# LoRA products ahead of z, z remainders on GpSimd, half of the thresholds chained, the first output tile in high and low passes

### Which function is being tuned?

```python
# x (64, 32, 512); weight (512, 512); lora_A (64, 512); lora_B (512, 64); 64 levels; W = weights[condition]: (64, 32, 32)
lora_delta = lora_B @ lora_A * (LORA_ALPHA / LORA_RANK)
cb = codebook / jnp.clip(jnp.max(jnp.abs(codebook)), 1e-08)
scale = jnp.exp(scale_log)
wg = (weight + lora_delta).reshape(O, I // GROUP, GROUP)
normalized = wg / scale
thresholds = (cb[:-1] + cb[1:]) * 0.5
idx = jnp.searchsorted(thresholds, normalized, side='left')
quantized = cb[idx]
w = quantized - normalized + normalized
w_q = (w * scale).reshape(O, I)
w_eff = w_q + lora_delta
x = x + x @ w_eff.T
x = x + jnp.einsum('bct,bcd->bdt', x, W)
```

### What was edited?

- The LoRA products all come ahead of the z pairs, the three dummy matmuls behind the pick are gone, and the six at the start multiply ones in place of zeros.
- ScalarE copies pairs 0 to 5 of z out of PSUM into x's own rows, which frees the banks. GpSimd rounds pairs 0 to 2 and subtracts for pairs 0 to 5; ScalarE rounds 3 to 5 from SBUF. Pairs 6 and 7 still use `less_high`.
- GpSimd also places half of the early expert blocks and all of the late ones.
- Of the eight thresholds four are chained: a comparison times what the thresholds above it gave, whose next step ScalarE adds between; one addition takes in all four. Adding the identity moves from GpSimd to VectorE, and normalizing tiles 2 and 3 from ScalarE to VectorE.
- The four products of weight tile 0 run their passes with z_hi first and the z_lo passes later; the products take seven PSUM banks in turn in place of four.

```diff
@@ -32,9 +32,9 @@
 NB = 4
 N_OUT = OC * NB
 WARM_UP = 6
-KEEP_WARM = 3
 HALF_RT = RT // 2
 TURN0_AFTER = 6
+LINKS = 4
...
@@ -42,8 +42,11 @@
 PICK_BANK = 7
 Z_SLOTS = 3
 FIRST_Z_BANK = 2
-OUT_BANKS = (1, 2, 3, 4)
-LAST_BANKS = (6, 7)
+OUT_BANKS = (1, 6, 7, 2, 3, 4, 5)
+
+POOL_ROUNDS = (0, 1, 2)
+POOL_LOW = (0, 1, 2, 3, 4, 5)
+PE_LOW = (6, 7)
...
@@ -181,6 +191,12 @@
 
         def pair(zz, p):
             return zz[:, :, 2 * p * P:2 * (p + 1) * P].rearrange("t g (s n) -> t s g n", s=2)
+
+        def z_rows(p):
+            return x_sb[:, 2 * p:2 * p + 2]
+
+        def z_kept_rows(p):
+            return z_rows(p).rearrange("t s (g n) -> t s g n", g=G)
 
...
             pool.wait_ge(diagonal_ready, 2)
+
+            pool.wait_ge(blocks_clear, 1)
+            pool.wait_ge(pick_turned, 1)
+            for q in (0, 1):
+                nc.gpsimd.tensor_copy(own_block(q, 0), turned_block(q, 0)).then_inc(pool_blocks_ready, 1)
+            pool.wait_ge(late_blocks_clear, 1)
+            for q in range(PB):
+                nc.gpsimd.tensor_copy(own_block(q, HALF_RT), turned_block(q, HALF_RT)).then_inc(late_blocks_ready, 1)
...
-            def complete(u):
-
-                pool.wait_ge(fixed_made, u + 1)
-                own = fixed[:, u, u * P:(u + 1) * P]
-                nc.gpsimd.tensor_tensor(own, own, ident[:], ALU.add).then_inc(identity_added, 1)
-                pool.wait_ge(identity_added, u + 1)
-
+            def round_z(p):
+                pool.wait_ge(z_kept[p], 1)
+                nc.gpsimd.tensor_copy(pair(z_hi, p), z_kept_rows(p)).then_inc(z_hi_ready[p], 1)
+
+            def low_z(p):
+                pool.wait_ge(z_kept[p], 1)
+                pool.wait_ge(z_hi_ready[p], 1)
+                nc.gpsimd.tensor_tensor(pair(z_lo, p), z_kept_rows(p), pair(z_hi, p).bitcast(F32), ALU.subtract
+                                        ).then_inc(z_lo_ready[p], 1)
+
+            pool.wait_ge(late_blocks_ready, PB)
             pool.wait_ge(levels_counted, 1)
             used_levels = pool.value_load(count_i[0:1, 0:1], min_val=1, max_val=L)
             with pool.If(used_levels > SLOTS + 1):
-                for u in range(OC):
-                    complete(u)
-                    search_all(u)
-                    pool.sem_inc(fixed_ready, 1)
+                pool.wait_ge(fixed_made, 1)
+                search_all(0)
+                pool.sem_inc(fixed_ready, 1)
             with pool.If(used_levels <= SLOTS + 1):
                 for u in range(OC):
-                    complete(u)
+                    pool.sem_inc(fixed_ready, 1)
+            for p in POOL_LOW:
+                if p in POOL_ROUNDS:
+                    round_z(p)
+                low_z(p)
+            with pool.If(used_levels > SLOTS + 1):
+                for u in range(1, OC):
+                    pool.wait_ge(fixed_made, u + 1)
+                    search_all(u)
                     pool.sem_inc(fixed_ready, 1)
...
-            def place_blocks(first):
-                for q in (2, 3):
-                    nc.scalar.activation(own_block(q, first), turned_block(q, first), ACT.Copy
-                                         ).then_inc(blocks_ready if first == 0 else late_blocks_ready, 1)
-
             def keep_delta(u):
                 act.wait_ge(lora_ready, u + 1)
                 nc.scalar.activation(delta[:, u], ps[:, LORA_BANKS[u]], ACT.Copy, scale=LORA_SCALE
                                      ).then_inc(delta_ready, 1)
 
             act.wait_ge(blocks_clear, 1)
-            act.wait_ge(late_blocks_clear, 1)
             act.wait_ge(pick_turned, 1)
-            place_blocks(0)
-            keep_delta(0)
-            place_blocks(HALF_RT)
-            for u in range(1, OC):
+            for q in (2, 3):
+                nc.scalar.activation(own_block(q, 0), turned_block(q, 0), ACT.Copy).then_inc(act_blocks_ready, 1)
+            for u in range(OC):
                 keep_delta(u)
 
-            def high_z(p):
+            def z_rows_in_psum(p):
+                return ps[:, z_banks(p)].rearrange("t s (g n) -> t s g n", g=G)
+
+            def keep_z(p):
                 act.wait_ge(z_ready, p + 1)
-                nc.scalar.activation(pair(z_hi, p), ps[:, z_banks(p)].rearrange("t s (g n) -> t s g n", g=G), ACT.Copy
-                                     ).then_inc(z_hi_ready, 1)
+                nc.scalar.activation(z_rows(p), ps[:, z_banks(p)], ACT.Copy).then_inc(z_kept[p], 1)
+
+            def round_z(p):
+                act.wait_ge(z_ready, p + 1)
+                nc.scalar.activation(pair(z_hi, p), z_rows_in_psum(p), ACT.Copy).then_inc(z_hi_ready[p], 1)
+
+            def round_kept_z(p):
+                act.wait_ge(z_kept[p], 1)
+                nc.scalar.activation(pair(z_hi, p), z_kept_rows(p), ACT.Copy).then_inc(z_hi_ready[p], 1)
 
             def low_z(p):
-                act.wait_ge(z_less_hi, p + 1)
-                nc.scalar.activation(pair(z_lo, p), ps[:, z_banks(p)].rearrange("t s (g n) -> t s g n", g=G), ACT.Copy
-                                     ).then_inc(z_lo_ready, 1)
-
-            def normalize(u):
-                act.wait_ge(scaled, 1)
-                act.wait_ge(wg_ready[u], 1)
-                for g in range(G):
-                    group = slice(g * P, (g + 1) * P)
-                    last = nc.scalar.activation(norm[:, u, group], wg[:, u, group], ACT.Copy, scale=rscale[:, u, g:g + 1])
-                last.then_inc(normed[u], 1)
+                act.wait_ge(z_less_hi[p], 1)
+                nc.scalar.activation(pair(z_lo, p), z_rows_in_psum(p), ACT.Copy).then_inc(z_lo_ready[p], 1)
+
+            links = [0]
+
+            def raise_link(i):
+                links[0] += 1
+                act.wait_ge(link_cut, links[0])
+                nc.scalar.activation(raised[:], kept[:], ACT.Identity, bias=top_step[:, i:i + 1]
+                                     ).then_inc(link_raised, 1)
...
-            for p in range(PAIRS):
-                high_z(p)
-                if p > 0:
-                    low_z(p - 1)
-                if p == TURN0_AFTER:
-                    high_m(0)
-            low_z(PAIRS - 1)
-            for n in range(N_OUT - 1):
-                if n % NB == NB - 1:
-                    high_m(n // NB + 1)
-                copy_out(n)
-                if n == 0:
-                    normalize(2)
-                if n == NB:
-                    normalize(3)
+            keep_z(0)
+            act.wait_ge(slots_found, SLOTS)
+            raise_link(1)
+            keep_z(1)
+            raise_link(2)
+            keep_z(2)
+            raise_link(3)
+            keep_z(3)
+            keep_z(4)
+            keep_z(5)
+            round_kept_z(3)
+            high_m(0)
+            round_z(6)
+            raise_link(1)
+            round_z(7)
+            round_kept_z(4)
+            round_kept_z(5)
+            raise_link(2)
+            low_z(6)
+            raise_link(3)
+            low_z(7)
+            copy_out(0)
+            copy_out(1)
+            high_m(1)
+            copy_out(2)
+            copy_out(3)
+            for u in range(1, OC - 1):
+                raise_link(1)
+                raise_link(2)
+                copy_out(u * NB)
+                raise_link(3)
+                copy_out(u * NB + 1)
+                copy_out(u * NB + 2)
+                high_m(u + 1)
+                copy_out(u * NB + 3)
+            for b in range(NB - 1):
+                copy_out((OC - 1) * NB + b)
...
-            def keep_warm(n):
-                for _ in range(n):
-                    nc.tensor.matmul(ps[:, FIRST_Z_BANK, 0:P], warm_w[:], warm_w[:], start=True, stop=True)
-
             pe.wait_ge(warm_ready, 1)
-            keep_warm(WARM_UP)
+            for _ in range(WARM_UP):
+                nc.tensor.matmul(ps[:, FIRST_Z_BANK, 0:P], one_w[:], one_w[:], start=True, stop=True)
 
...
                 if p == 0:
                     pe.wait_ge(blocks_clear, 1)
-                    pe.wait_ge(blocks_ready, PB)
+                    pe.wait_ge(act_blocks_ready, 2)
+                    pe.wait_ge(pool_blocks_ready, 2)
...
                 if p >= Z_SLOTS:
-                    pe.wait_ge(z_lo_ready, p - Z_SLOTS + 1)
+                    pe.wait_ge(z_kept[p - Z_SLOTS], 1)
...
-            def accumulate(dst, u, n_cols, next_u=None):
-                k = 0
-                for mm, zz in ((m_hi, z_lo), (m_hi, z_hi), (m_lo, z_hi)):
-                    if mm is m_lo:
-                        pe.wait_ge(m_lo_ready, u + 1)
-                        if next_u is not None:
-                            turn(next_u)
-                    for g in range(G):
-                        last = nc.tensor.matmul(dst, mm[:, u, g * P:(g + 1) * P], zz[:, g, n_cols],
-                                                start=(k == 0), stop=(k == 3 * G - 1))
-                        k += 1
-                last.then_inc(out_ready, 1)
-
-            def product(n):
-                u, b = n // NB, n % NB
```

(209 more changed lines are left out.)

1 line of the change is left out of this document (removed).

### What does the profiler show before the change?

How to read it: one execution, slowest core, us unless ns; L and a number is a source line. 1 busy time by engine, 2 the same in 40 slices (tenths; PEclk the granted TensorE clock), 3 DMA queues, 4 the chain that set the end, 5 groups by cost and what they waited for, 6 DMA issues and landing times.

```text
span 82.0 us, 1140 instructions
## 1 busy us (share of the span) xinstructions
PE 78.3 (95%) x392; PEld 63.5 (77%) x392; DVE 59.9 (73%) x169; ACT 37.4 (46%) x57; POOL 5.1 (6%) x13
## 2 busy tenths in 40 slices
PE   4999999999999999999999999999999999999960
PEld 4827359569999999888887888888788887888950
DVE  3789999999999970999999999999999703000000
ACT  1906380087888889819522245125022214202230
POOL 4400000003000200004000004000000000000000
PEclk9999999999999999999999999999999999999999
DMA  1699999960000000000333123312311330333051
GB/s 26 201 335 366 403 393 386 384 253 3 0 8 0 0 0 0 0 0 0 128 128 136 45 83 132 128 49 79 128 75 53 128 130 6 128 128 121 7 192 64
DMA packets 5526, 9.90 MB, mean 121 GB/s; under 512 B 656, under 2 KB 944, under 8 KB 5520
## 3 DMA queue, kind: packets, MB, share of 16 engines
q1 hardware_dynamic: 5328, 9.77, 32.7%
q10 hardware_dynamic: 192, 0.06, 0.4%
HBM read 5.63 MB, written 4.19 MB: 120 GB/s over the span
## 4 chain that ended last, share of the span: by engine, by line
PE 95%; ACT 0%; DVE 0%; issue 0%
PE ps L445 54%; PE ps L416 20%; PE ps L399 7%; PE ps L391 5%; PE ps L423 5%; PE ps L468 2%; PE ps L434 2%; ACT x_sb L384 0%; DVE warm_w L506 0%
## 5 line engine op out<-in xcount | busy, mean ns | idle before, releaser
L646 DVE TENSOR_TENSOR acc<-acc,jump 128x512 f32<-128x512 f32 x28 | 19.1, 681 | 0.1
L416 PEld LDWEIGHTS ps<-blocks,x_sb 128*128 128x128 f32 x128 | 16.9, 209 | 2.7 <-issue 2.3
L365 ACT ACTIVATE x_sb<-ps 128x512 f32<-128x512 f32 x15 | 9.0, 598 | 21.2 <-PE ps L445 21.2
L445 PE MATMUL ps<-z_hi,m_lo 128*128 128x512 f32 (+1 forms) x68 | 17.7, 382 | 0.0
L632 DVE TENSOR_SCALAR jump<-norm,top,top_step 128x512 f32<-128x512 f32 x32 | 17.4, 555 | 0.1
L416 PE MATMUL ps<-blocks,x_sb 128*128 128x128 f32 x128 | 17.5, 295 | 0.0
L445 PE MATMUL ps<-z_lo,m_hi 128*128 128x512 f32 (+1 forms) x68 | 17.5, 379 | 0.0
L445 PE MATMUL ps<-z_hi,m_hi 128*128 128x512 f32 (+1 forms) x68 | 17.3, 377 | 0.0
L445 PEld LDWEIGHTS ps<-z_lo,m_hi 128*128 128x128 f32 x68 | 12.2, 188 | 2.8 <-ACT m_hi L360 0.6
L445 PEld LDWEIGHTS ps<-z_hi,m_hi 128*128 128x128 f32 x68 | 12.4, 188 | 2.4
L445 PEld LDWEIGHTS ps<-z_hi,m_lo 128*128 128x128 f32 x68 | 12.1, 188 | 2.3 <-DVE m_lo L623 0.2
(11 more groups left out here) (73 smaller groups left out, 47.5 us busy)
## 6 DMA issues: line engine op xcount, KB each, us to landing
x_sb<-in_x SPq DMA_DIRECT2D x8, 512.0 KB, 8.6
out<-x_sb SPq DMA_DIRECT2D x15, 256.0 KB, 2.5
w_sb<-in_weight SPq DMA_DIRECT2D x4, 256.0 KB, 8.2
lora_sb<-in_lora SPq DMA_DIRECT2D x1, 256.0 KB, 3.7
out<-x_sb SPq DMA_DIRECT2D x2, 128.0 KB, 1.9
halves<-in_experts SPq DMA_DIRECT2D x1, 64.0 KB, 2.0
levels_sb<-in_levels ACTq DMA_DIRECT2D x1, 40.0 KB, 2.6
tok_sb<-in_tokens ACTq DMA_DIRECT2D x1, 16.0 KB, 2.2
```

The costliest lines, as they stand in the source:

```text
L365: nc.scalar.activation(out_sb[:, n], out_bank(n), ACT.Copy).then_inc(out_copied, 1)
L416: last = nc.tensor.matmul(z_bank(r)[:, g], x_sb[:, r, g * P:(g + 1) * P], blocks[:, r], start=(g == 0), stop=False, skip_group_check=True)
L445: last = nc.tensor.matmul(dst, mm[:, u, g * P:(g + 1) * P], zz[:, g, n_cols], start=(k == 0), stop=(k == 3 * G - 1))
L646: a = run(V.tensor_tensor(acc[:], acc[:], jump[:, s % 3], ALU.add))
```

### What were the times without the change?

| | |
|---|---|
| time, median of 3 runs | 84.21 us |
| the three runs | 80.43, 84.21, 87.66 us |
| span of the profiled execution | 82.0 us (no other time of this execution is given) |
| TensorE (PE) busy, weight loads (PEld) | 78.3 us (95%), 63.5 us (77%) |
| VectorE (DVE) busy | 59.9 us (73%) |
| ScalarE (ACT) busy | 37.4 us (46%) |
| GpSimd (POOL) busy | 5.1 us (6%) |
| moved by DMA | 9.90 MB |

### Did it help?

New time over old: 1.154, so slower.

The change made the kernel slower: 92.86 us, median of 4 runs (92.82 to 92.86), against 82.42 us for the kernel before (80.43 to 87.66; the median of 84.21 us above is that of three of these four runs). The forecast was 79.6 us, in a range of 75.0 to 84.5. The ratio is 1.154, 95% interval 1.151 to 1.157. The runs of the kernel before lie in three groups, near 80.5, 83.5 and 87.7 us, the ratios in this document are to the lowest group, and the medians are those of all runs.

What follows compares the result with a forecast made beforehand. TensorE was taken to bound the kernel: 84.2 us less about 3 for sure (2.8 subtractions and 1.58 dummies off, 1.5 LoRA added), less part of the clock's gain of up to 5, gave 79.6 us, range 75.0 to 84.5.

Steps and rivals of the forecast that it cites:

- GpSimd's risk: GpSimd's six remainders at 2.5 to 3 us and three roundings at 1.4 us end at 38 or 39 us, just in time.
- unlikely case: GpSimd's remainders take 4 us or more, sharing the way to SBUF and slowing VectorE: about 86.5 us; slower given 0.09.
- likeliest case: Whole kernel: 84.2 us less 3 for sure, less part of the clock's gain, 79.6 us; VectorE about level with TensorE.
- The sure gain: TensorE's queue: six of eight z subtractions leave, 0.47 us each, 2.8 us in all.
- VectorE saves 1.4 us a tile: VectorE's quantizing: four comparisons and four additions become one comparison, three combined operations and one addition, about 1.4 us less per tile.
- Dummies of ones may raise the speed earlier: TensorE's start: ones may speed LoRA products and z pair 0, up to 5 us less; held a little under even.
- LoRA ahead and the dropped dummies about cancel: TensorE's start: dummies behind the pick save 1.58 us, LoRA products 2 and 3 in the slow stretch cost 1.5 us.
- The rival forecast: GpSimd remainders of 4 us or more make TensorE wait 5 us and more before the low passes: 86.5 us; slower given 0.09.

Runs made afterwards that it cites:

- the fastest version: Changed kernel without GpSimd work after 3 us, eleven dummies, m_hi before tile 1's first link, m_lo(0) right behind VectorE's first comparison: 80.57 us against 83.22 for the kernel before.

### Why was the prediction wrong?

**The main cause.** The forecast was 79.6 us, at most 84.5, and the kernel took 92.86. GpSimd's work on z held up VectorE's. A VectorE comparison in SBUF, or an addition or combined operation of two SBUF tiles, that begins while GpSimd adds or copies in SBUF ends only with it: 2.84 us in place of 0.74, 2.57 in place of 0.54. With nothing but idle GpSimd work on as many elements added, the kernel before went from 83.1 to 93.3 us (part of which can be TensorE's late rise in speed; 5.9 us are left against an execution with the same rise); with z's work taken off GpSimd and the rest kept, the changed kernel went from 92.9 to 82.4 us.

**The step that failed.** The prediction took GpSimd's risk to be its own speed: would six subtractions and three roundings be ready by 39 us? Its sizes were right, 2.7 and 1.4 us against 2.5 to 3 and 1.4. It counted them against GpSimd's deadline alone and left the effect on VectorE to its unlikely case, as "sharing its way to SBUF". In the likeliest case VectorE "stays about level with TensorE". Measured, the first weight tile took 17.1 us from its first comparison to the start of its last step in place of 8.8 us without GpSimd's z work. The trace of the kernel before had a hint: a comparison that began beside one of GpSimd's small additions took 0.68 us in place of 0.53.

```profile
18.26 0.83 POOL L292 TENSOR_TENSOR fixed<-fixed,ident 128x128 f32<-128x128 f32 x1 [15.23 <-DVE fixed L618]
...
18.70 0.68 DVE L632 TENSOR_SCALAR jump<-norm,top,top_step 128x512 f32<-128x512 f32 x1
...
19.90 0.53 DVE L632 TENSOR_SCALAR jump<-norm,top,top_step 128x512 f32<-128x512 f32 x1
```

**How 8 us of VectorE became 10 of the kernel.** ScalarE's queue is in order, and a link of the chain stood in it ahead of the copy that frees z's banks, so VectorE's delay reached TensorE twice: 3.6 us for a bank and 2.8 us for the tile. After these idle stretches TensorE ran at its lower level, and a z pair took 3.4 us in place of 1.8. Waits of 7.5 us in all, and an estimated 4 us of low speed, less the 2.8 us of work saved, make the 9 us by which the profiled span grew.

**The sure gain was real, but had nothing to rest on.** Six subtractions less are 2.8 us of TensorE's work. They count only while TensorE never waits, and it waited 7.5 us in sum (3.9 for banks, 3.6 for weight tiles). With z's split back on TensorE and ScalarE, and so without this gain, the changed kernel was 2.8% slower than the kernel before in its lowest group of times.

**"VectorE saves 1.4 us a tile" was half the account.** From one tile's last step to the next, the kernel before took 11.9 us (tile 1 to 2) and the changed kernel, where GpSimd was idle, 11.6 us. The prediction named the normalizing that moved to VectorE without a price (0.7 us) and left out the identity (0.3 us); the two took most of the gain. Freed of its conflicts, with the speed up early and a better order in ScalarE's queue, the same chain belongs to the fastest version (80.6 us). A kernel with the same eleven dummies and without the chain took 82.0 us, but it also lacks the seven banks and the high and low passes of the first tile, so that the 1.4 us between them isn't the chain's alone.

**"Dummies of ones may raise the speed earlier" was wrong.** Ones alone gave 87.7 us, 4 us slower than the median before; this much rests on six runs, and only one of them has a trace (rise at about 23 us). With eleven dummies in place of six it rose before the LoRA products in every trace, at about 7 us at the latest, with zeros as with ones (82.04 and 82.05 us). That LoRA ahead and the dropped dummies about cancel was right: 83.05 us with these alone against 83.56.

**The rival forecast** named the shared way to SBUF, but let it act through slow remainders of 4 us each, for which TensorE would wait ahead of the low passes, and came to 86.5 us. TensorE never waited for a remainder, and none had to be slow. Remainders of 2.7 us were enough, since it is VectorE that stands.

What stays open: why the speed rises at about 4.6 us in some runs of the same start and at about 16.5 us in others. That the three groups of times of the kernel before come from it is argued from two traces, one with the rise at 15.6 us (span 82.0 us) and one of the kernel with ones, with the rise at 23 us (span 85.7, time 87.6 us); no trace of its lowest group was taken.

### What carries over to other kernels?

Before work goes to GpSimd, lay VectorE's timeline beside it: an fp32 comparison in SBUF or an operation of two SBUF tiles that begins while GpSimd adds or copies in SBUF waits until that instruction ends, and cutting GpSimd's work in pieces here only moved the wait to GpSimd (588 ns a piece of 128 elements). Give GpSimd such work only where VectorE is idle or reads an operand from PSUM. A handshake between two in-order queues also ties everything queued behind it, so price it by what stands behind the wait in both.

### What did the runs show of the hardware beyond that?

- The comparison that takes 0.43 us from SBUF takes 0.69 us from PSUM, but is never held up there. Even a GpSimd memset holds the SBUF form (0.87 us), while an addition of two SBUF tiles passes a memset untouched.
- The granted clock is printed as 1.00 from the start, yet until the rise a z pair takes 3.7 us and afterwards 1.8, as at the levels of 1.2 and 2.4 GHz. With six dummies the rise came at about 4.6, 8, 15.6, 16.5 or 23 us, the last some 12 us after z pair 0 had begun. If the groups of times come from it, it was worth up to 7 us between runs of one kernel. Except in the version with padded rows, where it rose at about 8 us, TensorE's records run without a break from 1 us to the rise. The Trainium skill (TensorE: Matmul & The Clock Gate, "What's actually happening") has the lower speed as the state until TensorE has been busy for a while; by that rule the rise would have come early in every trace, and with up to 22 us of unbroken records before it, these traces differ. The late rises came after small matmuls of 34 and 64 rows, and with these padded to 128 rows z pair 0 was at full speed in the one trace; two unpadded traces had an early rise as well, so that it isn't shown that rows matter.
